# Exchanging two pieces of work in the attention pipeline of an AdaLN and mixture-of-experts block

### Which function is being tuned?

```python
h = layernorm(x) * (1 + ca) + sa
q, k, v = (unit(h @ W.T + b) for W, b in ...)   # unit: FFT, f / (|f| + 1e-8), inverse FFT
s = cumsum(ifft(fft(k) * fft(v)).real, axis=sequence)
x = x + ga * ifft(fft(s) * conj(fft(q))).real
h = layernorm(x) * (1 + cb) + sb
x = x + gb * moe(h)        # 8 experts, the top 2 of each token, swiglu with limits
```

### What was edited?

On TensorE the first low piece of a block is made ahead of the Nyquist columns, from block 2 on. On ScalarE its eviction is moved from behind the copies of the Nyquist columns to the place between the last two evictions of the transform and the last square. The list of the PSUM banks follows the new order.

```diff
@@ psum_plan
         elif t < NBLK:
+            items.append(("lo", t + 1, 0))
             if t + 1 < NBLK:
                 items.append(("ny", t + 1, 0))
-            items.append(("lo", t + 1, 0))
@@ tensor
                 elif t + 1 < NBLK:
                     project(t + 1)
                     transform(t + 1)
+                    low_piece(t + 1, 0)
                     nyquist_cols(t + 1)
-                    low_piece(t + 1, 0)
                 else:
                     low_piece(t + 1, 0)
@@ scalar, evacuate(t)
                     if c == 2 and t == 1:
                         split_weights(2)
+                    if c == 2 and t >= 2:
+                        low_piece(t, 0)
                     act.wait_ge(z_ready, 6 * t + 2 * c + 2)
                     nc.scalar.activation(sq[:, c], z[:, t % 2, c, :, 0:BLK], ACT.Square).then_inc(sq_ready, 1)
...
                 nc.scalar.activation(z[:, t % 2, :, RE, BLK:NB], cols, ACT.Copy).then_inc(ny_out, 1)
-                if t >= 2:
-                    low_piece(t, 0)
```

### Where does the old version spend its time?

One profiled execution on the slowest core, in us unless ns is written; L12 is line 12 of the kernel. 1 busy time (PEld: TensorE's weight loads), 2 busy tenths in 40 slices (PEclk: granted clock), 3 DMA queues, 4 the chain that ended last, 5 costly groups with the idle time before them and its releaser, 6 DMA issues.

```text
span 586.1 us, 13013 instructions
## 1 busy us (share of the span) xinstructions
PE 543.3 (93%) x3963; PEld 405.9 (69%) x3964; DVE 476.3 (81%) x1059; ACT 295.8 (50%) x501; POOL 283.0 (48%) x197
## 2 busy tenths in 40 slices
PE   8998999999999976688899999999999999999991
PEld 6544565555557443536588888888888888888870
DVE  1288889999999989979678888888888888888881
ACT  4776688878697863654333343333333333333330
POOL 0004033431523252000638877777877888887643
PEclk9998999989998996868999999999999999999997
DMA  8323644563745427724567797786786797867533
GB/s 309 128 97 108 192 123 130 160 162 109 215 108 158 132 90 248 294 40 74 150 131 102 126 150 120 141 149 113 135 149 115 134 143 146 139 134 120 78 41 36
DMA packets 82120, 79.52 MB, mean 136 GB/s; under 512 B 45140, under 2 KB 71892, under 8 KB 81816
## 3 DMA queue, kind: packets, MB, share of 16 engines
q0 software_dynamic: 16912, 31.74, 30.9%
q1 hardware_dynamic: 63864, 46.28, 30.0%
q10 hardware_dynamic: 1296, 0.87, 0.5%
HBM read 44.06 MB, written 22.23 MB: 113 GB/s over the span
## 4 chain that ended last, share of the span: by engine, by line
PE 63%; DVE 25%; issue 4%; ACT 3%; DMA 2%; POOL 2%; POOLq 0%; ACTq 0%; DVEq 0%
PE ps L798 31%; PE ps L817 15%; PE ps L545 7%; DVE region L1281 3%; POOL region L1702 2%; PE ps L604 1%; DVE region L1328 1%; PE ps L617 1%; DVE region L1425 1%; DMA out_rows<-w_stage,region 1%; DVE region L1296 1%; DVE region L1322 1%; DVE region L1323 1%; DVE region L1420 1%; DVE region L1245 1%
## 5 line engine op out<-in xcount | busy, mean ns | idle before, releaser
L798 PE MATMUL ps<-region,w_sb 128*128 128x256 f16 (+1 forms) x1872 | 195.0, 263 | 1.9 <-issue 1.0
L798 PEld LDWEIGHTS ps<-region,w_sb 128*128 x1872 | 170.3, 98 | 21.7 <-issue 2.8
L1733 POOL DMA_INDIRECT out_rows<-w_stage,region x71 | 125.2, 1763 | 59.3 <-DVE w_stage L1641 23.7
L1723 POOL DMA_INDIRECT region<-h_scratch,region x71 | 94.6, 1333 | 69.8 <-DVE region L1564 46.7
L1165 ACT ACTIVATE region<-region 128x1024 f16<-128x1024 f32 (+1 forms) x39 | 38.3, 982 | 129.0 <-DVE region L1617 129.0
L817 PE MATMUL ps<-region 128*128 x852 | 99.4, 273 | 2.0 <-DVE region L1623 1.7
L1609 DVE TENSOR_SCALAR region<-ps,region 128x256 f32<-128x256 f32 (+1 forms) x156 | 64.0, 456 | 45.2 <-PE ps L798 43.6
L817 PEld LDWEIGHTS ps<-region 128*128 128x128 f16 x852 | 82.7, 98 | 12.9 <-issue 3.2
L1153 ACT ACTIVATE region<-ps,region 128x256 f32<-128x256 f32 (+1 forms) x156 | 62.3, 450 | 56.1 <-PE ps L798 53.3
L545 PE MATMUL ps<-region 128*128 128x512 f32 x192 | 84.2, 595 | 3.2 <-ACT region L915 3.2
L1702 POOL TENSOR_TENSOR region<-region 128x512 f32<-128x512 f32 x30 | 37.2, 1266 | 96.3 <-DVE region L1308 96.3
(11 more groups left out here) (237 smaller groups left out, 704.5 us busy)
## 6 DMA issues: line engine op xcount, KB each, us to landing
w_stage<-in_w SPq DMA_DIRECT2D x20, 512.0 KB, 3.7
region<-in_x SPq DMA_DIRECT2D x8, 512.0 KB, 7.4
out_rows<-region SPq DMA_DIRECT2D x8, 512.0 KB, 3.0
h_scratch<-gb_bc SPq DMA_DIRECT2D x4, 1024.0 KB, 6.7
h_scratch<-region SPq DMA_DIRECT2D x8, 512.0 KB, 3.2
region<-region POOLq DMA_DIRECT2D x7, 512.0 KB, 4.5
region<-in_ramp SPq DMA_DIRECT2D x1, 2064.0 KB, 9.9
region<-in_w SPq DMA_DIRECT2D x4, 512.0 KB, 6.6
```

The lines of the kernel that those rows point to most:

```text
L798: mm = pe.matmul(ps[:, GV + 2 * half + a, (f % 2) * MT:(f % 2) * MT + wide], w, xg_t[:, s, xa * KD + k, 0:wide], start=(n == 0), stop=(n = ...
L1723: G.indirect_dma_start(out=xg_rows[:, t % XG, u, :], out_offset=None, in_=h_scratch, in_offset=bass.IndirectOffsetOnAxis(ap=idx, axis=0)). ...
L1733: G.indirect_dma_start(out=out, out_offset=bass.IndirectOffsetOnAxis(ap=scatter_idx[:, at:at + 1], axis=0), in_=y_sb[:, t % 2, u, :], in_o ...
```

### What were the times without the change?

| | |
|---|---|
| median of 3 runs | 590.76 us (588.21 to 591.04) |
| profiled execution | 588.21 us, its span 586.1 us |
| TensorE busy over the span | 543.3 us (93%) |
| VectorE busy | 476.3 us (81%) |
| ScalarE busy | 295.8 us (50%) |
| VectorE busy, 140 to 150 us | 9.79 of 10 us |
| TensorE busy, 140 to 150 us | 10.00 of 10 us |
| granted clock of TensorE, 150.0 to 155.5 us | 1.00 |
| the same, 126.2 to 127.7 and 127.7 to 129.4 us | 0.75, 0.50 |
| the same, 177.8 to 179.7 and 179.7 to 181.5 us | 0.59, 0.50 |

### What was predicted before the run?

VectorE was taken to bound the first 230 us, where the change acts. A gain of 0 to 0.5 us, and up to 1 us either way from TensorE's clock, gave 590.4 us, range 587.2 to 593.0.

### Faster or slower?

Change in run time: +0.58%.

| | before | after |
|---|---|---|
| median | 590.18 us (588.21 to 592.31, 20 runs) | 593.39 us (589.13 to 599.01, 20 runs) |
| profiled execution, its span | 588.21 us, 586.1 us | 594.56 us, 592.4 us |
| granted clock, median over the executions | 0.952 (29) | 0.944 (51) |
| first expert matmul starts, profiled execution | 285.39 us | 290.56 us |

The ratio is 1.0058, with a 95% interval of 1.0043 to 1.0073. The granted clock is the mean over the span of each execution; the number of executions stands in brackets (the clocks of before were taken with the first four experiments). The ratio and the 51 leave out the two slowest executions of the changed kernel, 598.38 us (0.938) and 599.01 us (0.929). The profiled execution of after is slower than its median: it shows 6.3 us more than the profiled one of before, the medians 3.2 us.

A forecast was written before the change was run, and what follows sets the result against it.

The forecast's parts named there:

- Exchanged, both are done when they were before ..., so the prefix sums that VectorE waits for do not move: On TensorE, the exchanged low piece and Nyquist columns end as before, transposes start on time, prefix sums stay in place.
- Up to 1 us either way from TensorE's clock: In the blocks of the first 230 us, TensorE's clock could add or take up to 1 us.
- The strongest way to the other side: Narrow Nyquist matmuls adjoin the transposes, the clock falls in four more blocks, VectorE waits: 595 us; slower by over 0.5%, 0.09.
- That the square would start later: ScalarE's last square starts 1.1 to 1.2 us later; its reader on VectorE starts over 7 us after its end, nothing lost.
- The gain: Behind the Nyquist copies ScalarE is free up to 0.6 us sooner, which can give back VectorE's 0.3 us wait once.

The follow-up runs named there:

- the first four experiments: Against before (590.23 us): TensorE's order alone, 593.60; ScalarE's order alone, 597.37; transposes directly behind the Nyquist columns, 589.52; whole change with two matmuls behind those columns, 591.38 us.

### Why was the prediction wrong?

The forecast was 590.4 us, within 587.2 to 593.0, with a chance of 0.83 for within 0.5% and 0.09 for slower by more. Measured were 593.39 us for 590.18 us before.

**Main cause.** The exchange on TensorE makes its granted clock fall to half more often, and for longer, in a stage where TensorE and VectorE are both nearly always busy. With that exchange alone, and ScalarE's program untouched, the kernel took 593.6 us for 590.2 us. Over the executions the granted clock had a median of 0.944 for 0.952; between 64 and 215 us of the profiles it was 0.94 for 0.98. When two more 512-wide matmuls were put behind the Nyquist columns of the changed kernel, the clock rose to 0.954 and the time fell to 591.4 us in spite of the added work; the same two matmuls ahead of the low piece left the clock at 0.939 and the time at 596.7 us. In the profile of after, the 3.15 us lost between blocks 1 and 7 stand in three blocks, each with a fall of the clock (1.26, 1.29 and 0.60 us), and in none without.

**Size.** An estimate from the executions' clocks: 0.944 for 0.952 over some 592 us is 2 x 0.008 x 592 = 9.5 us more at half clock, so about 4.7 us of TensorE's full-speed work delayed. The medians show 3.2 us. Not every fall costs time: one at 183 to 188 us in the profile of after lengthened its block by nothing (25.47 us before and after).

**"Exchanged, both are done when they were before ..., so the prefix sums that VectorE waits for do not move."** This is the step that failed, in its second half. The exchanged pair did take as long as before: in the first block with gate transposes, these start 3.29 us after the pair's start for 3.28 us. But the prefix sums moved. The clock fell during the transposes, the second low piece took 2.02 us for 1.08 us, and the prefix sums ended 4.08 us after the transposes' start for 2.52 us. VectorE waited for prefix sums three times, 2.9 us in all, between 90 and 215 us, where it was once and 0.9 us. In the first changed block the clock fell only behind the prefix sums. There it was the third low piece that came late (2.06 us for 1.10 us). ScalarE waited for it, its roots came late, VectorE waited 1.09 us for them, and the block took 1.26 us more.

**"Up to 1 us either way from TensorE's clock."** This is the term of the sum that was mis-sized: the exchange on TensorE alone cost 3.4 us. The profile before showed both levels for the same instructions: the transposes took 1.9 us in one block and 1.06 us in the next, and the clock had fallen to 0.50 in two of the five blocks that have them. That the same order of work fell in some blocks and held in others was a sign, seen afterwards, that an exchange there need not be neutral. In the profile of after it fell in four places for two.

**The strongest way to the other side** named this cause, with 595 us and a chance of 0.09 for any loss over 0.5%. Its mechanism was half right. It had the clock fall in all four blocks that had held. Two of them fell (one of the falls came behind the prefix sums), and the transposes took 1.05 to 1.52 us, not 1.7 us. That the Nyquist matmuls come next to the transposes is not enough: with the transposes moved directly behind the Nyquist columns and no low piece ahead of them, the kernel took 589.5 us at a clock of 0.955. The Trainium skill, "TensorE: Matmul & The Clock Gate", Part 1, says that the clock follows how busy the array has been, with two levels, 1.2 and 2.4 GHz. The trace agrees on the levels: the same low piece takes 1.02 or 2.02 us, and in slices of 1 us the granted clock lies between 0.50 and 1.00 only where it falls or rises. The section "HAM oscillation — how this bites in real kernels" there puts the falls down to gaps in which the array is idle. Here the measurement decides otherwise: the profile shows no idle time before any matmul from 128.68 to 136 us, and the clock fell inside that stretch.

**ScalarE.** That the square would start later, and that its reader on VectorE would come late enough to lose nothing, was right for the change: counted from the end of the transform on TensorE it started 0.9 us later (forecast were 1.1 to 1.2 us), and its reader came 6.3 us behind its end. With TensorE's order alone the time is the same, 593.6 us. But the prediction argued from the square's reader only. With ScalarE's part made alone, so that it waits 2.69 us, the kernel took 597.4 us: TensorE waited 5.0 us for the gate columns and VectorE 3.8 us for a square root, both of which stand behind the square in ScalarE's order. An engine's order passes a delay on to what stands behind it.

**The gain** of up to 0.5 us, from ScalarE being free sooner for the root that VectorE waited 0.3 us for, is not shown. The wait is gone from the profile of after, but also from that of the kernel with TensorE's order alone, where ScalarE's program is as before.

**Left open.** The runs do not tell what exactly makes the clock fall. The changed kernel has one wide piece more ahead of the Nyquist columns and one less behind them, and no run changes one of these alone. In three of its four falls the clock was down before the second low piece began. By then its order of work in the block differs from that of the kernel with the transposes directly behind the Nyquist columns, which took 589.5 us, only in the wide piece ahead. So the number of wide pieces that come before the prefix sums does not account for these falls.

Nor does the mean clock carry the whole loss. Among executions with a mean clock of 0.947 to 0.952, those of before have a median of 590.6 us (28) and those of after 593.1 us (16). Where in the execution the falls lie can make this difference, but one profile of each doesn't show it. A second effect is on record: with the two wide matmuls put behind the Nyquist columns of the kernel before, the clock was 0.954, and yet seven of 12 executions took 593.4 to 596.0 us while five took 588.7 to 589.6 us.

In the profiled executions of all four kernels that evict the low piece ahead of ScalarE's last square, the clock fell already at 30 to 34 us, ahead of every changed instruction, and the first large reciprocal started at 39.2 to 39.5 us; in the four others it did not, and it started at 37.5 to 37.7 us. It is one execution of each, and the medians with and without that part of the change are the same, 593.4 and 593.6 us, so it isn't part of what was found.

### What carries over to other kernels?

Before matmuls are reordered on a TensorE that is always busy, look at the granted clock slice by slice, and at one shape's durations from block to block. Where the clock already falls to half around narrow matmuls (a few columns each) in some blocks, an exchange of a narrow and a wide group can have a price that the sum of durations does not show, and it has to be measured. Here two wide matmuls of 0.22 us behind the narrow ones bought back 2.0 us in the changed kernel, and the same two ahead of them cost 3.3 us; but behind the narrow ones in the old order they raised the median from 590.8 to 593.5 us. When work is moved in an engine's order, follow what stands behind it in that order, not only the reader of what was moved.

### What was not expected of the hardware?

TensorE's clock falls to half with no idle time in the profile: in the changed kernel the busy share is 25.48 of 26 us between 120 and 146 us at a mean clock of 0.93, and with two wide matmuls put ahead of the low piece it is 12.00 of 12 us between 130 and 142 us at 0.72. The mean clock differs from one execution of a kernel to the next: 0.929 to 0.956 for the changed kernel, whose times go from 589.1 to 599.0 us, and 0.947 to 0.958 for the one before, from 587.7 to 592.8 us.
